# The last three attentions, the fp8 product and the last layer of a four-layer gated block: five stages become one, with a chain of steps for each batch

## The chip, the cores and the metric

The kernel runs on the 8 NeuronCores of one Trainium2 chip. Each core computes two of the 16 batches, without a word to the others. The metric is the device time in microseconds (us) of the slowest core. A core has five engines with a queue each: TensorE (PE; its weight loads are shown as PEld), VectorE (DVE), ScalarE (ACT), GpSimd (POOL) and SyncE (SP, which here issues DMAs and clears semaphores). Each queue is worked off in order.

## The reference

The block has four layers, and each layer an attention and a feed-forward part. Each part is added to x through a gate. The part that the change touches is the last attention of three and what stands between:

```python
# x: (16, 128, 128) = batches, tokens, features; ctx_1024: (16, 128, 128); 16 heads of 8
x = x + tanh(g_xattn[2]) * L2_xattn(layernorm(x), ctx_1024, ...)   # "third attention"
x = x + tanh(g_ffn[2])   * L2_ffn(layernorm(x), kernel, ...)       # "fp8 product"
x = x + tanh(g_xattn[3]) * L3_xattn(layernorm(x), ctx_1024, ...)   # own attention, last attention, dense layer
x = x + tanh(g_ffn[3])   * L3_ffn(layernorm(x), w1, b1, w2, b2)    # hidden layer of 512, in reduced precision

def L2_xattn(query, context, Wq, Wk, Wv, Wo):
    scores = einsum('bqhd,bkhd->bhqk', query @ Wq.T, context @ Wk.T) / sqrt(8)
    return (softmax(scores) over the values context @ Wv.T) @ Wo.T
def L2_ffn(x, kernel, input_scale, kernel_scale, bias):
    x_q = (bf16(x) / s_in).astype(float8_e4m3fn); k_q = (kernel / s_k).astype(float8_e4m3fn)
    return bf16((x_q @ k_q) * (s_in * s_k)) + bias
def L3_xattn(inputs, context_seq, ...):
    a = layernorm(inputs + relu(mha(inputs, masked=True) @ Wo1 + bo1), g1, b1)
    c = 2 * relu(mha(context_seq keys and values, queries from a) @ Wo2 + bo2); c = layernorm(c, g2, b2)
    return layernorm(c + relu(c @ Wf + bf), g3, b3)
def L3_ffn(x, w1, b1, w2, b2):
    hq = float_quantize(relu(x @ w1.T + b1), 4, 3)                 # and w2 likewise
    return float_quantize(hq @ float_quantize(w2, 4, 3).T + b2, 5, 10)
```

## The kernel before, in words

The kernel is ten stages, one behind the other: `attention0`, `experts0`, `attention` (second), `router1`, `experts1`, `attention` (third), `fp8_product`, `attention` on its own keys, `attention` (last) and `last_layer`. Each stage is a function that writes the program of each engine as a list of instructions with semaphore waits, in an order set by hand. A stage takes one of two memory regions, P and Q, in turn, and its semaphores are cleared by SyncE once the next stage has started (`Stage.enter`, `Stage.clear`). X (in the profile `pack_first`) holds the residual, Y the result inside the fourth layer, LT the transposed input of the projections. PSUM has eight banks of 512 fp32 columns.

One call of `attention` works on its two batches b = 0, 1 as follows. The steps are named as the prediction names them.

- Raw turn (L1330): TensorE transposes the input, ScalarE copies it to LT (L1449), TensorE multiplies by Wq (L1245, and by Wk, L1247, with own keys). VectorE takes mean and variance meanwhile (L474 to L478), and GpSimd the root of the variance (L486), which is applied later.
- Strips: ScalarE writes the rounded high part of the queries (L1420), VectorE the low part (L1484). TensorE brings them into strips (L1259), four groups of heads, and the strips are copied to `Qs` (L1433 and L1493, for batch 0 in halves on ScalarE and VectorE). With own keys the same happens for the keys (L1488, L1259, L1436, L1496).
- Scores (L1278): two halves, each in a pair of banks; batch 0 and 1 use the same two pairs, `pair = (c.P[:, 0:2, :], c.P[:, 2:4, :])`. With the causal mask, `seed` (L1271) first puts the mask into the pair by two matmuls of 512 columns. VectorE takes the negative maxima of each half (L1500).
- Maxima: TensorE brings queries and maxima into strips again (L1259), copied to `Qn` by ScalarE for batch 0 (L1460) and VectorE for batch 1 (L1539).
- Weights (L1299): scores again, transposed and with the maximum taken off, in the same pairs; ScalarE takes the exponential of each bank (L1440) into `PrT`.
- Sums (L1307): values times weights, with a row for the total; copied to `OS` (L1545; L1547 and L1466 for batch 1), turned (L1316), divided by the total (L1506, L1508), turned back (L1321, copy L1445), multiplied by Wo (L1325) and added (L1517, or L1520 with L1524 or L1526).

`keep_warm(c, pe, n, bank)` issues n matmuls of zeros by zeros of 512 columns (L385), "fillers" below. The list `FILL` says how many stand at each of 14 places of an attention, `FILL_OWN` the same for the one with own keys:

```python
FILL = (0, 1, 6, 3, 6, 2, 3, 2, 0, 1, 0, 0, 2, 2)
FILL_OWN = (0, 1, 3, 1, 3, 0, 0, 1, 0, 0, 0, 0, 2, 2)
```

`fp8_product` rounds the normalised input of both batches to the fp8 grid by nine VectorE operations on 256 columns (`fp8_round`, L1591 to L1607), transposes (L1952), multiplies (L1957), scales (L1967) and adds (L1941, L1944). `last_layer` normalises (L427, L431, L440), multiplies by Wf (L2020), turns back (L2024), adds (L2058), normalises and adds twice (L409 to L437, L2064, L2070), turns (L445), multiplies by w1 (L2031) and w2 (L2036), and writes X (L2081), again with both batches in one instruction where it can.

## Time and profile before

| what | value |
|---|---|
| three timed runs, slowest core | 223.88, 241.7, 241.7 us (median 241.7) |
| the profiled execution, its own time | 224.16 us |
| its span, core 4 (the slowest; the others 219.5 to 221.0) | 221.4 us |
| PE / PEld / DVE / ACT / POOL busy, share of the span | 92% / 68% / 57% / 39% / 25% |
| granted TensorE clock, mean of each core | 0.996 to 0.999 |
| the stage before writes X of batch 0, from which the third attention starts | 129.48 us |
| instructions | 4445 |

The span runs from the first to the last instruction of the core. The profiled execution's own time is 2.8 us longer than its span. A PE that is busy 92% is not doing useful work 92% of the time: the fillers are counted as busy.

### The profile page before, as it was taken

How to read it: one execution, taken by the hardware profiler on the slowest of the kernel's cores; microseconds unless marked ns; L12 is line 12 of the kernel's file. 1: busy time of each engine (PE TensorE's matmuls, PEld its weight loads, DVE VectorE, ACT ScalarE, POOL GpSimd, SP SyncE). 2: the span in 40 equal slices, each digit the busy share in tenths (PEclk: the TensorE clock that was granted, in tenths of full speed). 3: DMA queues.
4: the chain of work that ended last, by engine and by line, in shares of the span. 5: the costliest groups of instructions: out<-in, count | busy, mean ns of one | idle time of the engine just before them, and what ended most of it. 6: DMA issues, size and time to landing. Idle time of an engine off the chain costs nothing.

```text
span 221.4 us, 4445 instructions; the slowest of 8 cores (219.5 to 221.4 us)
## 1 busy us (share of the span) xinstructions
PE 204.3 (92%) x1703; PEld 150.7 (68%) x1721; DVE 126.4 (57%) x400; ACT 86.3 (39%) x233; POOL 55.0 (25%) x85
## 2 busy tenths in 40 slices
PE   0799979899999999999999999999999999999992
PEld 0677668699999667649978866764476655675451
DVE  1269993578855666457486245547565166627433
ACT  2029995472324324413442312440344523261110
POOL 1200439587894100021020010002330002001510
PEclk9999999999999999999999999999999999999999
DMA  6999999500000069850000000000000000000000
GB/s 190 273 282 303 346 324 342 183 0 3 1 1 3 0 207 349 252 192 0 0 4 1 3 0 0 3 0 3 0 0 0 3 3 0 0 3 0 1 0 24
DMA packets 3908, 18.27 MB, mean 83 GB/s; under 512 B 816, under 2 KB 1200, under 8 KB 3248
## 3 DMA queue, kind: packets, MB, share of 16 engines
q1 hardware_dynamic: 3744, 16.88, 24.4%
q0 software_dynamic: 144, 1.11, 1.6%
q8 instruction: 13, 0.21, 0.4%
q14 instruction: 7, 0.06, 0.1%
HBM read 17.86 MB, written 0.13 MB: 81 GB/s over the span
## 4 chain that ended last, share of the span: by engine, by line
PE 74%; DVE 12%; POOL 5%; issue 4%; DMA 2%; ACT 1%; POOLq 0%; DVEq 0%; ACTq 0%
PE P L385 13%; PE P L1307 6%; PE P L1054 5%; PE P L1299 4%; PE P L1278 4%; PE P L1259 4%; PE P L1039 3%; PE P L1041 3%; PE P L1040 3%; PE P L675 3%; POOL experts_ew_low L357 2%; PE P L697 2%; PE P L685 2%; PE P L1784 2%; PE P L1806 2%
## 5 line engine op out<-in xcount | busy, mean ns | idle before, releaser
L385 PE MATMUL P<-zeros 128*128 128x512 bf16 x205 | 54.1, 380 | 0.8 <-ACT attn_Qs L1433 0.2
L385 PEld LDWEIGHTS P<-zeros 128*128 128x128 bf16 x221 | 20.6, 100 | 15.3
L1500 DVE TENSOR_REDUCE attn_q_strips<-P 128x8 fp32r<-128x1024 f32 x16 | 19.6, 1225 | 6.1 <-PE P L1278 5.9
L1440 ACT ACTIVATE attn_PrT<-P 128x512 f32<-128x512 f32 x32 | 17.1, 597 | 10.4 <-PE P L1299 10.3
L486 POOL TENSOR_TENSOR rstd<-attn_ve,minus_half 128x1 f32<-128x1 f32 x8 | 4.6, 577 | 59.1 <-DVE attn_ve L478 59.1
L1095 ACT ACTIVATE experts_gelu<-P 128x256 f32<-128x256 f32 (+1 forms) x24 | 9.0, 383 | 14.8 <-PE P L1041 10.8
L357 POOL TENSOR_TENSOR experts_ew_low<-ew,experts_ew_high 128x704 fp32r<-128x704 f32 x8 | 14.1, 1760 | 0.6
L1039 PE MATMUL P<-experts_x_high,experts_ew_high 128*128 128x256 f32 (+1 forms) x48 | 14.1, 293 | 0.0
L486 POOL TENSOR_TENSOR rstd<-attn_in_ve,minus_half 128x1 f32<-128x1 f32 x8 | 4.4, 551 | 38.7 <-DVE attn_in_ve L478 38.5
L1307 PE MATMUL P<-attn_PrT,V 128*9 128x128 f32 x256 | 13.6, 273 | 0.0
L1041 PE MATMUL P<-experts_x_low,experts_ew_high 128*128 128x256 f32 (+1 forms) x48 | 13.5, 282 | 0.0
L1040 PE MATMUL P<-experts_x_high,experts_ew_low 128*128 128x256 f32 (+1 forms) x48 | 13.5, 281 | 0.0
L1115 DVE TENSOR_TENSOR experts_hidden<-P,experts_gelu 128x256 f32<-128x256 f32 (+1 forms) x24 | 9.8, 421 | 6.3 <-ACT experts_gelu L1095 6.3
L796 ACT ACTIVATE attn_probs<-attn_probs,attn_minus_max 128x128 f32<-128x128 f32 x32 | 12.5, 404 | 0.0
L1054 PE MATMUL P<-ew,experts_hidden 128*128 128x128 f32 (+1 forms) x96 | 11.9, 275 | 0.1
L1278 PEld LDWEIGHTS P<-Ks,attn_Qs 32*128 32x128 f32 x128 | 8.4, 185 | 4.7 <-issue 1.7
L1054 PEld LDWEIGHTS P<-ew,experts_hidden 128*128 128x128 f32 (+1 forms) x96 | 11.3, 191 | 0.3 <-issue 0.3
L1299 PEld LDWEIGHTS P<-attn_Qn,Ks 32*128 32x128 f32 x128 | 8.3, 185 | 4.5 <-issue 4.3
L1307 PEld LDWEIGHTS P<-attn_PrT,V 128*9 128x9 f32 x256 | 10.0, 90 | 1.8
L1299 PE MATMUL P<-attn_Qn,Ks 32*128 32x128 f32 x128 | 10.6, 283 | 0.8 <-issue 0.8
L1259 PE MATMUL P<-pack_ones,attn_q_strips 128*128 128x128 f32 x64 | 11.1, 296 | 0.2 <-DVE attn_q_strips L1484 0.2
L1259 PEld LDWEIGHTS P<-pack_ones,attn_q_strips 128*128 128x128 f32 x64 | 9.0, 190 | 3.4 <-issue 1.5
(296 smaller groups left out, 421.8 us busy)
## 6 DMA issues: line engine op xcount, KB each, us to landing
ew<-in_ew SPq DMA_DIRECT2D x8, 544.0 KB, 23.6
ew<-in_ew SPq DMA_DIRECT2D x1, 4096.0 KB, 16.4
pack_router<-in_router SPq DMA_DIRECT2D x1, 1360.0 KB, 27.1
router_pack_expert_bias<-in_expert_bias SPq DMA_DIRECT2D x1, 1280.0 KB, 19.8
pack_ones<-in_ones POOLq DMA_DIRECT2D x1, 1088.0 KB, 13.2
pack_attention<-in_attention SPq DMA_DIRECT2D x1, 1024.0 KB, 19.0
pack_rows<-in_rows SPq DMA_DIRECT2D x1, 861.0 KB, 11.2
pack_last<-in_last SPq DMA_DIRECT2D x1, 576.0 KB, 27.8
```

Source lines behind the costliest of these rows:

```text
L357: g.tensor_tensor(c.ew_low[e % RING][:, :], w, high[:, :].bitcast(F32), ALU.subtract).then_inc(c.split_done, 1)
L385: pe.matmul(bank, c.warm[:, 0:128], c.warm[:, :], start=True, stop=True)
L1039: pe.matmul(dst, wh, xh[:, :], start=True, stop=False)
L1040: pe.matmul(dst, wl, xh[:, :], start=False, stop=False)
L1041: last = pe.matmul(dst, wh, xl[:, :], start=False, stop=True)
L1054: last = pe.matmul(down_bank(e)[:, toks(b)], Hd[e % 2][0:rows(f), f, toks(b)], w[0:rows(f), e, at:at + 128], start=(f == 0), stop=(f == LAST))
L1259: last = pe.matmul(dst, tile[:, g, :, :, :].rearrange("p j r d -> p (j r d)"), c.identr[:, :], start=True, stop=True)
L1278: last = pe.matmul(pair[n][:, k, toks(g)], Qs[b][rows, g, :], Ks[rows, g, toks(b)], start=not causal, stop=True, skip_group_check=causal)
L1299: last = pe.matmul(pair[n][:, k, toks(g)], Ks[rows, g, toks(b)], Qn[b][rows, g, :], start=not causal, stop=True, skip_group_check=causal)
L1307: last = pe.matmul(SUM(b, g)[32 * j:32 * j + DK + 1, :], V[:, b, 4 * g + j, :], PrT[b][j][:, g, :], start=True, stop=True)
L1440: s.activation(PrT[b][j][:, :, :].rearrange("p g q -> p (g q)"), pair[j // 2][:, j % 2, :], ACT.Exp).then_inc(exp_done, 1)
L1500: v.tensor_reduce(T[b][:, :, 2 * n:2 * n + 2, 3, 0].rearrange("p g j -> p j g"), pair[n].rearrange("p j (g k) -> p j g k", g=4), AX.X, ALU ...
```

## The change

The third attention, the fp8 product, the attention on its own keys, the last attention and the last layer become one stage, `chain`. What each step computes stays the same. What changes is:

- Semaphores are kept for each batch, and each step is a small function of the batch (and, for the attentions, of a = 2, 3, 4, and of the half n). The order of the calls on each engine is written out, so that a step of one batch can stand between two steps of the other, also across the old stages.
- The norms, the fp8 rounding, the product, the dense layer and the hidden layer are done for one batch at a time, with half the columns for each instruction and twice the instructions.
- A table `HOME` gives a PSUM bank or pair of banks to each step, batch and attention, in place of the fixed pairs. Where the two banks of a pair are not neighbours, the scores' maximum is two instructions (in `HOME` as it stands, they always are neighbours).
- The first query and key strips are copied whole by ScalarE. Sums are copied whole, by ScalarE. The mask's `seed` stands behind the wait for the strips.
- Of the fillers between 129.48 us and the end 72 are left of 151. Those in front of the first raw turn belong to the stage before and stay.
- A tile in region P may be used from `st.passed` on, when the stage before has left it.

The core of the diff:

```diff
+    def beside(self, region):
+        at = [self.c.regions[region][0]]
...
+    def passed(self, eng):
+        eng.wait_ge(self.c.cleared, self.index)
...
-        third = attention(c, 2, "Q")
-        product = fp8_product(c)
-        own = attention(c, 3, "Q", own_keys=True, causal=True, finish="relu_add")
-        fourth = attention(c, 4, "P", finish="relu_twice")
-        last = last_layer(c, out)
+        rest = chain(c, out)
...
+HOME = {
+    "raw": ((1, 7), (7, 2), (1, 7),),
...
+    "scores1": (((1, 2), (3, 4)), ((4, 5), (1, 2)), ((1, 2), (5, 6)),),
...
+        def scores(a, b, n):
+            pe.wait_ge(qs_done[b], a - 1)
+            if a == 3:
+                pe.wait_ge(ks_done[b], 1)
+            banks, Ks = pair(f"scores{n}", a, b), c.Ks[a - 1]
+            if a == 3:
+                seed(banks, 0)
+            for g in range(4):
+                for k in range(2):
+                    rows = strip(2 * n + k)
+                    last = pe.matmul(banks[:, k, toks(g)], Qs[b][rows, g, :], Ks[rows, g, toks(b)],
+                                     start=a != 3, stop=True, skip_group_check=a == 3)
+            last.then_inc(s_full[n][b], 1)
...
+        def strips(a, b):
+            act.wait_ge(z_full[b], a - 1)
+            s.copy(Qs[b][:, :, :].rearrange("p g q -> p (g q)"), bank("strips", a, b)).then_inc(qs_done[b], 1)
...
+        def sums(a, b):
+            act.wait_ge(o_full[b], 2 * (a - 1))
+            s.copy(OS[b][:, :], bank("sums", a, b)).then_inc(o_taken[b], 1)
...
+        def product_normal(b):
+            normal(b, 2, c.xb).then_inc(xb_done[b], 1)
+
+        def rounding(b):
+            dve.wait_ge(xb_done[b], 1)
+            fp8_round(c, dve, xq[:, b, :], c.xb[:, b, :], c.rscales[:, 0:1], [work[:, b, i, :] for i in range(5)], step[b]).then_inc(q8_done[b], 1)
...
+        finish(2, 1)
+        product_moments(1)
+        st.passed(dve)
+        product_normal(0)
+        rounding(0)
+        product_normal(1)
+        rounding(1)
+        product(0)
+        entry(3, 0)
+        product(1)
...
+        turn(3, 0)
+        sums(3, 1, 0)
+        turn_back(3, 0)
+        sums(3, 1, 1)
+        result(3, 0)
```

How it moves the instructions is shown at three places. The first is VectorE's queue in the fp8 product. Before, `xb` is the normalised input and `fp80_work` the scratch of the rounding, 256 columns for both batches:

```order
L427 TENSOR_SCALAR xb<-pack_first,attn1_mv_221,rstd 128x128
L1591 TENSOR_SCALAR fp80_work_230<-xb,rscales 128x256
L1593 TENSOR_SCALAR fp80_work_230<-fp80_work_230 128x256
L1594 TENSOR_TENSOR fp80_work_230<-fp80_work_230 128x256
L1596 TENSOR_SCALAR fp80_work_230<-fp80_work_230 128x256
L1598 TENSOR_SCALAR fp80_work_230<-fp80_work_230 128x256
L1600 TENSOR_TENSOR fp80_work_230<-fp80_work_230 128x256
L1602 TENSOR_SCALAR fp80_work_230<-fp80_work_230 128x256
L1604 TENSOR_TENSOR fp80_work_230<-fp80_work_230 128x256
L1607 TENSOR_TENSOR fp80_xq_223<-fp80_work_230 128x256
L1941 TENSOR_TENSOR fp80_yb_226<-fp80_y_225,bias2 128x256
L1944 SCALAR_TENSOR_TENSOR pack_first<-fp80_yb_226,pack_rows,pack_first 128x128 x2
```

After, from the last operation of batch 0's rounding on (`chain0_work`, 128 columns):

```order
L1598 TENSOR_TENSOR chain0_xq_224<-chain0_work_228 128x128
L2520 TENSOR_SCALAR xb<-pack_first,chain0_mv_216,rstd 128x128
L1582 TENSOR_SCALAR chain0_work_228<-xb,rscales 128x128
L1584 TENSOR_SCALAR chain0_work_228<-chain0_work_228 128x128
L1585 TENSOR_TENSOR chain0_work_228<-chain0_work_228 128x128
L1587 TENSOR_SCALAR chain0_work_228<-chain0_work_228 128x128
L1589 TENSOR_SCALAR chain0_work_228<-chain0_work_228 128x128
L1591 TENSOR_TENSOR chain0_work_228<-chain0_work_228 128x128
L1593 TENSOR_SCALAR chain0_work_228<-chain0_work_228 128x128
L1595 TENSOR_TENSOR chain0_work_228<-chain0_work_228 128x128
L1598 TENSOR_TENSOR chain0_xq_224<-chain0_work_228 128x128
L2593 TENSOR_TENSOR chain0_yb_227<-chain0_y8_226,bias2 128x128
```

The nine operations of one batch stand twice, and the addition of batch 0's product (`chain0_yb`) comes behind the rounding of batch 1.

The second is TensorE's queue at the first scores of the attention on its own keys. L1259 brings queries and keys into strips, L1271 adds the mask, L1278 are the scores. Before:

```order
L385 MATMUL P<-zeros 128x512 x3
L1259 MATMUL P<-pack_ones,attn2_q_strips0_231 128x128 x4
L1259 MATMUL P<-pack_ones,attn2_k_strips0_233 128x128 x4
L385 MATMUL P<-zeros 128x512
L1271 MATMUL P<-later,identb 128x512 x2
L1278 MATMUL P<-Ks3,attn2_Qs0_235 128x128 x8
L1259 MATMUL P<-pack_ones,attn2_q_strips1_232 128x128 x4
L1259 MATMUL P<-pack_ones,attn2_k_strips1_234 128x128 x4
L1271 MATMUL P<-later,identb 128x512 x2
L1278 MATMUL P<-Ks3,attn2_Qs0_235 128x128 x8
```

After (L2067 strips, L2086 and L2090, L2094 the projections, L2074 the mask, L2116 the scores):

```order
L2067 MATMUL P<-pack_ones,chain0_k_strips0_218 128x128 x4
L2067 MATMUL P<-pack_ones,chain0_q_strips0_193 128x128 x4
L2086 MATMUL P<-pack_attention,LT 128x128
L2094 MATMUL P<-pack_attention,LT 128x128
L2090 MATMUL P<-pack_attention,LT 128x128
L2074 MATMUL P<-later,identb 128x512 x2
L2116 MATMUL P<-Ks3,chain0_Qs0_195 128x128 x8
L2067 MATMUL P<-pack_ones,chain0_q_strips1_194 128x128 x4
L2067 MATMUL P<-pack_ones,chain0_k_strips1_219 128x128 x4
L2074 MATMUL P<-later,identb 128x512 x2
L2116 MATMUL P<-Ks3,chain0_Qs0_195 128x128 x8
```

The mask's matmuls stand in both right ahead of the scores, but before they were ahead of the wait for the strips and now are behind it. Batch 1's projections stand now between batch 0's strips and batch 0's scores, in place of a filler.

The third is TensorE's queue in the last layer. Before, `attn3_ONT1` is batch 1's part of the last attention, and L445, L2020, L2024, L2031 and L2036 are the steps of the layer:

```order
L1325 MATMUL P<-pack_attention,attn3_ONT1_283 128x128
L385 MATMUL P<-zeros 128x512 x12
L445 MATMUL P<-pack_first,xn 128x128 x2
L385 MATMUL P<-zeros 128x512 x2
L2020 MATMUL P<-LT,pack_last 128x256
L385 MATMUL P<-zeros 128x512 x3
L2024 MATMUL P<-pack_first,last0_fT_303 128x128 x2
L385 MATMUL P<-zeros 128x512 x25
L445 MATMUL P<-pack_first,xn 128x128 x2
L385 MATMUL P<-zeros 128x512 x3
L2031 MATMUL P<-LT,pack_last 128x256 x4
L2036 MATMUL P<-w2q,last0_hq_306 128x128 x8
```

After, where L2171, L2175 and L2179 are the first three of these steps for one batch, and L2183 is the turn ahead of the hidden layer:

```order
L2171 MATMUL P<-pack_first,xn 128x128
L2159 MATMUL P<-pack_attention,chain0_ONT1_214 128x128
L2175 MATMUL P<-LT,pack_last 128x128
L376 MATMUL P<-zeros 128x512
L2179 MATMUL P<-pack_first,chain0_fT_231 128x128
L376 MATMUL P<-zeros 128x512 x5
L2171 MATMUL P<-pack_first,xn 128x128
L376 MATMUL P<-zeros 128x512
L2175 MATMUL P<-LT,pack_last 128x128
L2179 MATMUL P<-pack_first,chain0_fT_231 128x128
L376 MATMUL P<-zeros 128x512 x5
L2183 MATMUL P<-pack_first,xn 128x128
```

Batch 0's steps of the layer now stand ahead of batch 1's last product of the attention (`chain0_ONT1`), and the 25 fillers in one place have become groups of five and of one between the steps of the two batches.

## Rows read from the trace of the kernel before

**Rows 1.** The page's part 4, by engine, share of the span

```profile
...
PE 74%; DVE 12%; POOL 5%; issue 4%; DMA 2%; ACT 1%; POOLq 0%; DVEq 0%; ACTq 0%
...
```

**Rows 2.** Busy us (x instructions) per engine, granted clock; stretch, length first

```profile
...
129.48:149.87 20.39, 19.87 (x192) 13.75 (x195) 10.61 (x22) 7.72 (x17) 1.10 (x2) 1.00 0.00 1
149.87:157.86 7.99, 7.76 (x39) 3.32 (x38) 5.44 (x20) 1.13 (x3) 1.85 (x8) 1.00 0.01 2
157.86:180.66 22.80, 22.39 (x207) 14.73 (x209) 11.85 (x27) 10.26 (x24) 2.97 (x6) 1.00 0.00 1
180.66:202.08 21.42, 20.48 (x193) 13.77 (x195) 11.68 (x26) 8.07 (x19) 1.12 (x2) 1.00 0.01 2
202.08:218.04 15.96, 14.70 (x71) 7.40 (x71) 8.30 (x33) 2.42 (x6) 5.25 (x8) 1.00 0.00 1
218.04:221.40 3.36, 0.00 (x0) 0.00 (x0) 0.61 (x2) 0.00 (x0) 0.00 (x0) 0.94 0.13 39
sum 91.92, PE 85.20 PEld 52.98 DVE 48.49 ACT 29.60 POOL 12.28; mean PE 14.20 PEld 8.83 DVE 8.08 ACT 4.93 POOL 2.05
```

**Rows 3.** Groups by line, TensorE, 129.4 to 221.4: busy us, mean ns, idle

```profile
...
L385 PE MATMUL P<-zeros 128*128 128x512 bf16 x147 | 38.2, 380 | 0.5 <-ACT attn_Qs L1433 0.2
...
```

**Rows 4.** Timeline, third attention: start us, length us, engine, line

```profile
...
133.69 0.37 ACT L1433 CAST attn_Qs<-P 128x256 fp32r<-128x256 f32 x1 [1.38 <-PE P L1259]
...
139.19 0.59 ACT L1460 CAST attn_Qn<-P 128x512 fp32r<-128x512 f32 x1 [2.93 <-PE P L1259]
...
140.43 0.66 PE L1299 MATMUL P<-attn_Qn,Ks 32*128 32x128 f32 x8
...
144.22 2.06 ACT L1440 ACTIVATE attn_PrT<-P 128x512 f32<-128x512 f32 x4 [0.48 <-PE P L1299]
...
150.87 0.34 DVE L1517 SCALAR_TENSOR_TENSOR pack_first<-P,pack_rows,pack_first 128x128 f32<-128x128 f32 x1
...
```

**Rows 5.** Timeline, fp8 product

```profile
...
152.71 0.35 DVE L427 TENSOR_SCALAR xb<-pack_first,attn_mv,rstd 128x128 bf16<-128x128 f32 x1 [0.51 <-POOL rstd L486]
153.09 0.35 DVE L1591 TENSOR_SCALAR fp_work<-xb,rscales 128x256 f32<-128x256 bf16 x1
...
155.42 0.43 DVE L1607 TENSOR_TENSOR fp_xq<-fp_work 128x256 bf16<-128x256 f32 x1
...
157.86 0.61 DVE L1944 SCALAR_TENSOR_TENSOR pack_first<-fp_yb,pack_rows,pack_first 128x128 f32<-128x128 bf16 x2
...
```

**Rows 6.** Timeline, VectorE, rounding of the weights in the router's stage

```profile
...
104.70 0.29 DVE L1591 TENSOR_SCALAR router_work<-kern,rscales 128x128 f32<-128x128 bf16 x1
...
106.29 0.29 DVE L1607 TENSOR_TENSOR kq<-router_work 128x128 bf16<-128x128 f32 x1
...
```

**Rows 7.** Timeline, attention on its own keys

```profile
...
171.19 0.61 PE L1271 MATMUL P<-later,identb 128*128 128x512 bf16 x2
...
172.43 1.08 ACT L1440 ACTIVATE attn_PrT<-P 128x512 f32<-128x512 f32 x2 [0.88 <-PE P L1299]
...
177.78 1.26 PE L1316 MATMUL P<-pack_first,attn_OS 128*128 128x128 f32 x8
...
181.69 0.29 DVE L1524 SCALAR_TENSOR_TENSOR Y<-attn_t_out,XN 128x128 f32<-128x128 f32 x1
...
```

**Rows 8.** Timeline, end of the last attention and last layer

```profile
...
203.28 0.23 DVE L1526 TENSOR_SCALAR Y<-attn_t_out 128x128 f32<-128x128 f32 x1
...
208.09 5.56 PE L385 MATMUL P<-zeros 128*128 128x512 bf16 x24
208.29 0.42 DVE L2058 TENSOR_TENSOR Y<-P,XN 128x256 f32<-128x256 f32 x1 [2.49 <-PE P L2024]
...
218.04 0.61 DVE L2081 SCALAR_TENSOR_TENSOR pack_first<-last_y,pack_rows,pack_first 128x128 f32<-128x128 f16 x2
...
```

**Rows 9.** Timeline, TensorE, start of the kernel

```profile
...
7.48 1.91 PE L675 MATMUL P<-pack_first,attn_pack_Lx 128*128 128x256 f32 x4
...
14.74 1.13 PE L675 MATMUL P<-pack_first,attn_pack_Lx 128*128 128x256 f32 x4
...
```

More of the change, by code:

```diff
@@ L284, in _ @@
                 routed.on_sync(sp)
-                third.on_sync(sp)
-                product.on_sync(sp)
-                own.on_sync(sp)
-                fourth.on_sync(sp)
-                last.on_sync(sp)
+                rest.on_sync(sp)
             @block.gpsimd
@@ L1907, in experts1 @@
     return run
-def fp8_product(c):
+HOME = {
+    "raw": ((1, 7), (7, 2), (1, 7),),
+    "queries": ((1, 7), (6, 2), (1, 7),),
+    "strips": ((1, 7), (6, 2), (1, 7),),
+    "scores1": (((1, 2), (3, 4)), ((4, 5), (1, 2)), ((1, 2), (5, 6)),),
+    "scores0": (((5, 6), (1, 2)), ((6, 7), (5, 6)), ((3, 4), (1, 2)),),
+    "maxima": ((7, 1), (7, 5), (7, 5),),
+    "weights0": (((6, 7), (1, 2)), ((1, 2), (2, 3)), ((1, 2), (6, 7)),),
+    "weights1": (((4, 5), (3, 4)), ((3, 4), (4, 5)), ((3, 4), (2, 3)),),
+    "sums": ((7, 1), (1, 2), (1, 7),),
+    "turn": ((7, 1), (1, 7), (1, 7),),
+    "result": ((7, 1), (1, 7), (1, 7),),
+    "rounded": ((1, 1),),
+    "product": ((1, 1),),
+    "keys": (None, (7, 7),),
+    "values": (None, (1, 3),),
+    "key_strips": (None, (7, 1),),
+    "normal": ((1, 1),),
+    "first": ((1, 1),),
+    "first_back": ((1, 1),),
+    "normal_last": ((1, 1),),
+    "hidden0": ((1, 7),),
+    "hidden1": ((7, 1),),
+    "second": ((6, 7),),
+}
@@ new lines, in chain, with pair @@
+        later = st.beside("P")
+        both = lambda n: [sem(f"{n}{b}") for b in range(B)]
+        halves = lambda n: [both(f"{n}_{k}_") for k in range(2)]
+        at = lambda step, a, b: HOME[step][a - 2][b]
+        bank = lambda step, a, b: c.bank[at(step, a, b)]
+        def pair(step, a, b):
+            low, high = at(step, a, b)
+            return c.P[:, low:high + 1:high - low, :]
+        T = [sb(f"q_strips{b}", [128, 4, 4, 4, DK], F32R) for b in range(B)]
+        Qs = [sb(f"Qs{b}", [128, 4, 128], F32R) for b in range(B)]
```

813 lines of the change are left out of this document (651 added, 162 removed).

## The prediction

> **What bounds the kernel now.** I read first the chain that ended last [rows 1]. TensorE carries 74% of it, which would say that TensorE bounds the kernel. The groups by line [rows 3] correct this: from 129.4 us on, 147 records are matmuls on a tile of zeros that only keep the engine busy (151 stand in the program, 4 records are missing). They start about (5.56 - 0.38) / 23 = 0.225 us apart [rows 8], so 151 of them fill some 34 of the 88.9 us between 129.48 and the last write of X, the second of the pair from 218.04 on, at 218.34 [rows 8]. They stand where nothing else could be done. So this part of the kernel is bound by the latency of one chain of steps, which passes from engine to engine.
>
> The table by stretch [rows 2] shows the same per engine. The five stretches are the third attention, the fp8 product, the attention on its own keys, the last attention and the last layer, cut where VectorE starts to write batch 0's result. VectorE is busy 48.5 us of 91.9 and ScalarE 29.6. The third thing to see is how close the two batches run: batch 1 ends the third attention at 150.87, 1.0 us behind batch 0 [rows 2, 4]; in the two others the distance is 1.0 and 1.2 us [rows 2, 7, 8]. Each stage starts both batches together, each therefore waits for the same engine at the same time, and in the thin parts (product, last layer) no engine has anything else to do.
>
> Everything ahead of 129.48 us is left as it is, and so is the tail of 3.36 us with the two stores [rows 2]. The profiled execution took 224.16 us, 2.8 us more than its span. I make the sum against it. It lies beside the lowest of the three timed runs (223.88); the other two took 241.7, which is the median. My forecast is for an execution like the profiled one.
>
> **The change, part by part.** I followed the new order by hand from 129.48: each step starts when its engine has finished the step ahead and when its input is there, at the distance that the same two steps show in this trace. The times that I give for the new kernel are such estimates, on the scale of this trace.
>
> *Third attention.* Four things move. The first query strips are copied whole by ScalarE (0.59 us, as the copy of the maxima at 139.19) instead of in halves (0.37) [rows 4]: 0.2 us later. The first weights followed the start of the copy of the maxima by 1.24 us (139.19 to 140.43), though the copy takes 0.59; three fillers stood between. With 0.1 us from the copy's end to the matmul that is 0.5 us to win. The second half of the weights now has banks of its own, so nothing waits for the exponentials to free the pair; the exponentials of batch 1 ended at 144.22 + 2.06 = 146.28 [rows 4], and I get 145.3. Last, the copies of the sums are whole and both on ScalarE behind all exponentials, where before batch 0's was VectorE's: I take 0.1 us lost for batch 1, since batch 0's copy (0.59) is done before batch 1's sums are. Result: batch 0 writes X at 149.0 and batch 1 at 149.9, **0.9 and 0.95 us** earlier.
>
> *Product.* Rounding took both batches at once, 153.09 to 155.42 from the first to the last of nine operations [rows 5]. The same nine operations on one batch's width stand in the trace too, for the weights: 104.70 to 106.29, so 1.6 us [rows 6]. Per batch it is 0.38 (normalise) + 1.6 + 0.3 (last operation) = 2.3 us, and VectorE has it twice. Batch 0 can start at 151.05, when its root is there, where before rounding waited for batch 1's normalisation at 152.71 [rows 5]. Batch 0 is rounded at 153.4 (2.5 us earlier), batch 1 at 155.65 (0.25 earlier). But VectorE's queue has batch 0's addition behind batch 1's rounding, so batch 0's X is written at 155.95: the lead is **1.9 us**. Batch 1's is written at 158.0 against 158.2 before: of its 0.95 us, 0.75 are given back, and **0.2** stay. SyncE has nothing here: the stage is entered as before, and the wait for the freed region is met some 15 us earlier.
>
> *Attention on its own keys.* The additions of the mask (two 128x512 matmuls, 0.61 us from the start of the first to the end of the second, 0.43 in the queue [rows 7]) were issued ahead of the waits; now they stand behind them. That puts 0.43 us into the path at the first scores and again at the first weights, 0.9 us for batch 0. The key strips and query strips come one after another through ScalarE: 0.2 us. Against this: the exponentials of batch 0 ended at 172.43 + 1.08 = 173.5 but its sums were turned only at 177.78 [rows 7], because both of batch 1's weights and all sums stood ahead on TensorE. In the new order the turn stands behind the weights of batch 1 alone: 3.0 us after the exponentials instead of 4.3, and no pair of banks is waited for (some 1.7 us over scores and weights). Together 1.1 lost and 3.0 won: 20.9 us for batch 0 instead of 22.8, its Y at 176.8 (before 180.66, **3.85 us** earlier). Batch 1 is held more often behind batch 0's steps. I get its Y at 180.1, **1.6 us** before 181.69.
>
> *Last attention.* Batch 0's raw turn and queries now run while batch 1 is still being finished. One hold counts: the low parts of batch 0's queries wait behind batch 1's finish in VectorE's queue, 0.9 us. For batch 0 I get 19.9 us instead of 21.4, for batch 1 19.7 instead of 21.6, with the same early turn as above. Y at 196.7 and 199.8, **5.4 and 3.5 us** earlier than 202.08 and 203.28.
>
> *Last layer.* Before, both batches go through it together, 203.28 to 208.29 up to the sum behind the first product and 10.05 us from there to the last X at 218.34 [rows 8], and TensorE's 25 fillers show that every engine waits for the next. Each step now carries half the columns. The first stretch loses 0.3 (copy of the turn), 0.45 (product) and 0.2 (its output), and gets 0.35 for a wait behind batch 0's moments on VectorE: 4.4 us. The second loses half of each pair of statistics, roots, additions and normalisations (1.5 us) and half of eight hidden passes, four output products and the final pair (1.25 us): 7.3 us. What now could hide is batch 0's share, which fits into batch 1's waits. X of batch 1 is written at 199.8 + 4.4 + 7.3 = 211.5, **6.8 us** before 218.34.
>
> *Sum for batch 1, which sets the end:* 0.95 - 0.75 + 1.4 + 1.9 + 3.3 = 6.8 us. **224.16 - 6.8 = 217.4 us**, 3% less.
>
> The fillers are cut from 151 to 72. If they only stood in idle time, that costs nothing; their cover is needed for TensorE's clock, which is a rival below.
>
> **Rivals.**
>
> *The schedule wins more.* A floor comes from TensorE: 88.9 - 34 for fillers leaves 55 us of work and gaps, and 72 fillers are 16 us, so 71 us would do, and the end would be 18 us earlier (206 us). A single batch without any hold takes, by the same distances, 16.6 + 6.4 + 18.6 + 17.0 + 11.4 = 70 us, and batch 1 runs 2.5 to 3 us behind: 73 us, 208 us in all. My walk has 82, so 9 us are holds between the batches. If half of what I hold is too long, it ends at 213. Against it speaks that engine queues are in order.
>
> *The queues hold each other.* Some 30 steps of one batch now stand behind a step of the other, among them the two named on VectorE and batch 0's hidden layer behind batch 1's last normalisation. If each such place costs 0.12 us more than I gave it, 3.6 us go and the time is 221, within 2% of before. The same time comes out if the interleaving does not do what it says, batch 1 being moved back by whatever batch 0 gains; the product, where 0.75 us is given back, is that in small. For it speaks that mistakes in such a walk add up on one side.
>
> *TensorE's clock falls: slower than before.* With 79 fillers fewer, gaps open: I get 1.1 us ahead of batch 0's turn in the product and about a third of the last 12 us. After the 7 us without TensorE work at the start of the kernel, four matmuls of one kind took 1.91 us and the same four 1.13 us some seven microseconds later [rows 9], a factor of 1.7. The 55 us of real work lie on the path for about 70% of their time, 39 us. At the lower level each such microsecond costs about 0.7 more. To be slower by 2% (228.6) the gain and another 4.5 us must be eaten, 11.3 us, so 16 us of path work, some 24 us of the new stage's 82, would have to run slow. Everywhere in this part of the trace the granted clock is 1.00, the level of 2.4 GHz, also from 202.08 to 218.04, where TensorE is busy 14.7 of 16 us; only behind the last matmul it is 0.94 [rows 2]. A gap of 1.1 us is far shorter than the 7 us of the start, which speaks against it. With a fall in the last 12 us alone, some 4 us of path work, it would be 220.
>
> The Trainium skill (TensorE: Matmul & The Clock Gate, "What's actually happening") says that the throttled clock is the default and that activity releases it, so less filler work is a danger by that rule; it is the rule behind this rival. The slow first matmuls agree with it, and no row of this trace shows such a fall in the middle of the work.
>
> **How the numbers follow.** A measurement of this kernel tells about 2% from no change, so between 219.4 and 228.4 it is the same as before. The walk as forecast (215 to 219.4): 0.54. More won (206 to 215, most near 213): 0.16. Holds that add up, or batches that push each other back (219.4 to 225): 0.22. Clock: 0.08, of which 0.06 slower by over 2% and 0.02 in between. So faster 0.70, same 0.24, slower 0.06. The range 213 to 222.5 leaves out the outer part of each rival, about 2 in 10.
>
> **What would show it.** In the profile after, the new stage should begin at 129.5 and batch 0's and 1's X and Y be written at 149.0/149.9, 156/158, 176.8/180.1, 196.7/199.8 and 210.5/211.5. The distance between the batches should grow from 1 to 2 or 3 us. Each stage's difference from these tells which step was wrong: the third attention should win little, the last layer most. The mask additions should come right behind the end of the strip copies. The granted clock should stay at 1.00. The forecast is wrong if waits on VectorE for the other batch's steps add up to more than 4 us, if batch 0's lead is gone when batch 1 ends, or if matmuls of one kind become longer late in the stage.

## The result and the profile after

The changed kernel takes **216.3 us** in the median of its comparable runs (215.97, 216.31, 216.40) against 223.47 and 223.88 for the kernel before: a ratio of **0.967** (95% interval 0.964 to 0.970), 3.3% faster. Runs in which cores of one die showed a much lower clock than the others (241.7 us before, 230.75 after) are left out. The profiled execution took 215.97 us, its slowest core, core 0, 214.2 us from the first to the last instruction.

The chain that ended last on that core (page, part 4) has a little less TensorE and more ScalarE than [rows 1]:

```profile
PE 70%; DVE 13%; POOL 5%; issue 5%; ACT 4%; DMA 2%; POOLq 0%; ACTq 0%; DVEq 0%
```

The cores have to be looked at first. In the kernel before all eight had a granted clock of 0.996 to 0.999. After (span, mean granted clock; the four cores left out have 211.3 to 212.6 us at 1.000):

```profile
core 0: 214.2 us, clock 0.976
core 1: 212.2 us, clock 1.000
...
core 3: 214.1 us, clock 0.976
...
core 7: 212.7 us, clock 0.995
```

Cores 0 and 3 are the slowest and are the ones with the lower clock. So the stages are read on core 1, where nothing disturbs them, and then on core 0. Core 1, cut where VectorE writes batch 0's result, as in [rows 2] (stretch, its length, busy us and instructions of PE, PEld, DVE, ACT, POOL, granted clock, DMA share, GB/s):

```profile
128.98:147.25 18.27, 16.76 (x180) 11.11 (x178) 8.85 (x19) 8.58 (x18) 1.60 (x7) 1.00 0.00 1
147.25:153.88 6.63, 4.95 (x24) 2.21 (x24) 6.18 (x29) 0.90 (x3) 1.23 (x3) 1.00 0.00 0
153.88:175.11 21.23, 20.70 (x199) 13.61 (x199) 9.23 (x20) 12.09 (x27) 4.04 (x8) 1.00 0.01 2
175.11:194.15 19.04, 17.40 (x181) 11.71 (x182) 9.86 (x23) 8.85 (x19) 1.95 (x4) 1.00 0.01 2
194.15:208.34 14.19, 10.77 (x56) 5.70 (x56) 10.03 (x40) 3.61 (x11) 4.21 (x8) 1.00 0.00 1
```

Every stage is shorter than in [rows 2]: 18.3 us for 20.4, 6.6 for 8.0, 21.2 for 22.8, 19.0 for 21.4, 14.2 for 16.0. From the stage before's write of X, with which the third attention starts, to the start of the last write of X the chain takes 80.26 us (128.98 to 209.24). It took 88.83 (129.48 to 218.31; [rows 8] show the last two writes as one row, and the prediction put the second at 218.34). That is 8.6 us less. Core 0 differs in one row alone:

```profile
127.92:149.21 21.29, 19.97 (x178) 13.32 (x178) 8.85 (x20) 8.58 (x18) 1.60 (x7) 0.76 0.00 1
```

Its third attention takes 21.3 us, 3.0 more, and its chain 83.27. TensorE alone in steps of 2 us (length, busy us and instructions, granted clock, DMA) shows why, first core 0, then core 1:

```profile
134.00:136.00 2.00, 1.61 (x28) 0.99 0.00 0
136.00:138.00 2.00, 1.75 (x10) 0.50 0.00 0
138.00:140.00 2.00, 2.00 (x20) 0.50 0.04 8
...
144.00:146.00 2.00, 2.00 (x34) 0.50 0.00 0
146.00:148.00 2.00, 1.90 (x23) 0.95 0.00 0
```

```profile
134.00:136.00 2.00, 2.00 (x31) 1.00 0.00 0
136.00:138.00 2.00, 1.61 (x23) 1.00 0.00 0
138.00:140.00 2.00, 1.59 (x23) 1.00 0.03 8
```

On core 0 the clock falls to 0.50, the lower of its two levels (1.2 GHz), at 136.0 and comes back at 146.2. From 132.5 us on TensorE had run the four halves of the scores (32-row products) with one filler among them, and stood idle 0.39 us. Core 1 ran the same instructions 1 us later and kept 1.00. In the kernel before eight fillers stood between the first half (134.26) and the last (139.08):

```profile
134.85 0.39 PE L385 MATMUL P<-zeros 128*128 128x512 bf16 x1
...
136.16 1.47 PE L385 MATMUL P<-zeros 128*128 128x512 bf16 x5
...
138.15 0.60 PE L385 MATMUL P<-zeros 128*128 128x512 bf16 x2
```

The timelines after show the price (start, length). Core 0, then core 1:

```profile
140.15 1.88 PE L2143 MATMUL P<-chain_PrT,V 128*9 128x128 f32 x16
141.96 1.14 PE L2133 MATMUL P<-chain_Qn,Ks 32*128 32x128 f32 x16
```

```profile
134.77 0.66 PE L2116 MATMUL P<-Ks,chain_Qs 32*128 32x128 f32 x8
135.36 0.39 PE L376 MATMUL P<-zeros 128*128 128x512 bf16 x1
135.68 0.69 PE L2116 MATMUL P<-Ks,chain_Qs 32*128 32x128 f32 x16
136.76 0.66 PE L2067 MATMUL P<-pack_ones,chain_q_strips 128*128 128x128 f32 x4 [0.39 <-DVE chain_q_strips L2544]
...
139.93 1.05 PE L2143 MATMUL P<-chain_PrT,V 128*9 128x128 f32 x16 [0.25 <-ACT chain_PrT L2390]
140.91 0.69 PE L2133 MATMUL P<-chain_Qn,Ks 32*128 32x128 f32 x16
141.53 1.05 PE L2143 MATMUL P<-chain_PrT,V 128*9 128x128 f32 x16
```

At clock 1.00 sixteen sums take 1.05 us, at 0.50 they take 1.88. The same rows show something the forecast did not have. Two halves issued one behind the other (sixteen products over 32 rows) take 0.69 us, when one half of eight takes 0.66, as it did in [rows 4]. The halves use different strips of 32 rows (`strip(2 * n + k)` in the diff).

The places of the other steps on core 1, VectorE (answering to [rows 5 to 8]):

```profile
149.65 0.29 DVE L1582 TENSOR_SCALAR chain_work<-xb,rscales 128x128 f32<-128x128 bf16 x1
...
153.42 0.29 DVE L1598 TENSOR_TENSOR chain_xq<-chain_work 128x128 bf16<-128x128 f32 x1
153.63 0.22 DVE L2593 TENSOR_TENSOR chain_yb<-chain_y,bias 128x128 bf16<-128x128 bf16 x1
153.88 0.35 DVE L2595 SCALAR_TENSOR_TENSOR pack_first<-chain_yb,pack_rows,pack_first 128x128 f32<-128x128 bf16 x1
...
155.67 0.43 DVE L2595 SCALAR_TENSOR_TENSOR pack_first<-chain_yb,pack_rows,pack_first 128x128 f32<-128x128 bf16 x1
...
178.22 0.29 DVE L2576 SCALAR_TENSOR_TENSOR Y<-chain_t_out,XN 128x128 f32<-128x128 f32 x1
...
197.20 0.23 DVE L2578 TENSOR_SCALAR Y<-chain_t_out 128x128 f32<-128x128 f32 x1
...
209.24 0.35 DVE L2647 SCALAR_TENSOR_TENSOR pack_first<-chain_y,pack_rows,pack_first 128x128 f32<-128x128 f16 x1
```

Batch 0's addition in the product (153.63) does stand behind all of batch 1's rounding, as forecast. The distance between the batches is 1.0, 1.8, 3.1 and 3.05 us at the ends of the four stages, and 0.9 at the last write.

### The profile page after: what moved, and what is told of

The parts are those of the page before. It is cut to its first block, busy times and chain, and to the rows that moved or that the text cites. A ratio compares the mean times of both kernels' runs of the same rounds, so it can differ in the third digit from the quotient of the medians.

```text
span 214.2 us, 4318 instructions; the slowest of 8 cores (211.3 to 214.2 us)
## 1 busy us (share of the span) xinstructions
PE 191.0 (89%) x1637; PEld 143.4 (67%) x1652; DVE 123.1 (57%) x406; ACT 90.8 (42%) x244; POOL 55.3 (26%) x89
## 3 DMA queue, kind: packets, MB, share of 16 engines
q0 software_dynamic: 144, 1.11, 1.6%
## 4 chain that ended last, share of the span: by engine, by line
PE 70%; DVE 13%; POOL 5%; issue 5%; ACT 4%; DMA 2%; POOLq 0%; ACTq 0%; DVEq 0%
PE P L376 9%; PE P L2143 6%; PE P L1045 5%; PE P L2067 3%; PE P L1030 3%; PE P L1032 3%; PE P L1031 3%; POOL experts_ew_low L348 3%; PE P L2133 2%; DVE chain_q_strips L2544 2%; PE P L666 2%; PE P L688 2%; PE P L1775 2%; PE P L676 2%; PE P L1797 2%
## 5 line engine op out<-in xcount | busy, mean ns | idle before, releaser
L376 PE MATMUL P<-zeros 128*128 128x512 bf16 x130 | 36.0, 384 | 0.8 <-issue 0.4
L1999 POOL TENSOR_TENSOR rstd<-chain_ve,minus_half 128x1 f32<-128x1 f32 x14 | 7.8, 559 | 60.3 <-DVE chain_ve L2505 60.2
L2544 DVE TENSOR_REDUCE chain_q_strips<-P 128x8 fp32r<-128x1024 f32 x12 | 14.2, 1222 | 3.9 <-PE P L2116 3.9
L2390 ACT ACTIVATE chain_PrT<-P 128x512 f32<-128x512 f32 x24 | 12.7, 599 | 7.8 <-PE P L2133 7.7
L1030 PE MATMUL P<-experts_x_high,experts_ew_high 128*128 128x256 f32 (+1 forms) x48 | 14.1, 294 | 0.0
L2143 PE MATMUL P<-chain_PrT,V 128*9 128x128 f32 x192 | 13.6, 315 | 0.1
L2143 PEld LDWEIGHTS P<-chain_PrT,V 128*9 128x9 f32 x192 | 9.0, 101 | 3.2 <-ACT chain_PrT L2390 0.5
L2067 PE MATMUL P<-pack_ones,chain_q_strips 128*128 128x128 f32 x48 | 8.7, 306 | 1.4 <-DVE chain_q_strips L2544 1.1
L1030 PEld LDWEIGHTS P<-experts_x_high,experts_ew_high 128*128 128x128 f32 (+1 forms) x48 | 8.7, 180 | 0.3 <-DVE experts_x_low L1096 0.3
L2067 PEld LDWEIGHTS P<-pack_ones,chain_q_strips 128*128 128x128 f32 x48 | 7.0, 206 | 2.9 <-DVE chain_q_strips L2531 0.9
L1031 PEld LDWEIGHTS P<-experts_x_high,experts_ew_low 128*128 128x128 f32 (+1 forms) x48 | 8.6, 180 | 0.0
L1032 PEld LDWEIGHTS P<-experts_x_low,experts_ew_high 128*128 128x128 f32 (+1 forms) x48 | 8.6, 179 | 0.0
## 6 DMA issues: line engine op xcount, KB each, us to landing
ew<-in_ew SPq DMA_DIRECT2D x8, 544.0 KB, 23.4
```

What stands on the lines that cost most here:

```text
L376: pe.matmul(bank, c.warm[:, 0:128], c.warm[:, :], start=True, stop=True)
L1030: pe.matmul(dst, wh, xh[:, :], start=True, stop=False)
L1031: pe.matmul(dst, wl, xh[:, :], start=False, stop=False)
L1032: last = pe.matmul(dst, wh, xl[:, :], start=False, stop=True)
L2067: last = pe.matmul(dst[:, toks(g)], tile[:, g, :, :, :].rearrange("p j r d -> p (j r d)"), c.identr[:, :], start=True, stop=True)
L2143: last = pe.matmul(bank("sums", a, b)[32 * j:32 * j + DK + 1, toks(g)], c.V[a - 1][:, b, 4 * g + j, :], PrT[b][j][:, g, :], start=True, st ...
```

## The experiments

Each kernel is the changed one with the edit shown. The measure is the chain as above, from the stage before's write of X to the last write of X: 80.26 us on a core at clock 1.00, 83.27 on one that fell. A ratio is to the kernel before, run on the same chip.

**The changed kernel again.** 

> The changed kernel as it is, so that the runs beside it have it on the same chip. Theory A (the fall of TensorE's clock in the third attention comes from what TensorE does there): about 216.3 us, granted clock 0.976 on two or more cores, the fall between about 136 and 146 us, those cores 1.5 to 3 us longer than the ones at 1.00. Rival (it came from the chip or the moment): another chip shows 1.00 on all cores and about 214.7 us.

215.98 us, ratio 0.963 (0.961 to 0.964). Five cores had a chain of 80.26 us; cores 1, 2 and 7 fell and had 83.27, 83.29 and 83.26. They had come into the stage at 127.37, 127.73 and 127.96 us, the other five at 128.46 to 129.75. So the fall is no matter of one execution: by their mean clock 2 to 4 cores fell in each comparable execution of this run, and 2 to 5 in those above. The cores run the same instructions, and in this execution those that fell came in first. But arrival alone does not decide. In the run with the lead held (below), which leaves the third attention as it is, core 7 came in at 127.83 and kept 1.00, while core 1 came in at 128.60 and fell. What decides which core falls stays open.

**Five fillers more.** 

> Five more 128-column fillers in the third attention: two for one ahead of scores(2,1,1), one between its halves, two ahead of maxima(2,0), four for three behind. Nothing is left out. Theory A (TensorE's clock falls there because 32-row products and short gaps took the place of the fillers that ran there before): clock 1.00 on all cores, the long third attention of 21.3 us goes back to 18.3 to 18.9, and the time is 1 to 2 us under the changed kernel, about 214.7. Rival B (the fall does not hang on these fillers): clock stays at 0.976 on two or more cores and the time rises by up to 5 x 0.06 = 0.3 us, 216.3 to 216.6.

```
         scores(2, 0, 0)
-        keep_warm(c, pe, 1, idle)
+        keep_warm(c, pe, 2, idle)
         scores(2, 1, 1)
+        keep_warm(c, pe, 1, idle)
...
+        keep_warm(c, pe, 2, idle)
         maxima(2, 0)
-        keep_warm(c, pe, 3, idle)
+        keep_warm(c, pe, 4, idle)
```

216.28 us, ratio 0.964 (0.962 to 0.967). A filler has 512 columns, not 128 as I wrote, and takes 0.21 us, so the 0.3 us of rival B was 1.05. Six of eight cores stayed at 1.00, with a chain of 81.4 us: the edit cost them 1.13. That is not the fillers' time alone, since one of them stands between the two halves of batch 1's scores, which then run one after the other (the second half, core 0):

```profile
136.62 0.66 PE L2116 MATMUL P<-Ks,chain_Qs 32*128 32x128 f32 x8 [0.25 <-issue]
```

The two cores that fell had 83.0. Falls came about as often as before (on 2 to 4 cores of each execution) but were shorter, from 136.8 to 140.2 us on core 2. So theory A missed in that the clock did not stay at 1.00, and what these fillers brought they cost again.

**Fillers in the gaps.** 

> Two more fillers in the third attention, each where TensorE of the changed kernel stands idle: one ahead of maxima(2,0) (idle 0.38 us there) and one ahead of sums(2,0,0) (0.25 us). A filler takes 0.21 us. Nothing is left out. Theory A (TensorE's clock falls to 0.50 in that stage on the cores that come in early, because too little of its work there counts, and each fall costs 3.0 us): two fillers raise it on some or all cores at 0 to 0.2 us; with all cores at 1.00 the time is 214.6 to 214.9. Rival B (two are too few): the same two or three cores at 0.976 and 216.0 to 216.4.

```
+        keep_warm(c, pe, 1, idle)
         maxima(2, 0)
...
         maxima(2, 1)
+        keep_warm(c, pe, 1, idle)
         sums(2, 0, 0)
```

215.50 us, ratio 0.962 (0.959 to 0.966). Seven cores had 80.24 to 80.28 us, so the two fillers cost nothing; core 4 fell and had 82.85. Both sides were half right: in the comparable executions one or two cores fell, fewer than before, not none.

**No fillers.** 

> All 72 fillers of the chain from the third attention on are taken out; they compute nothing that is used. Theory A: TensorE's clock stands at 0.50 over most of the 80 us; the third attention alone lost 3.0 us by 10 us at that level, so 50 to 80 us of it cost 10 to 20 us: 226 to 236. Rival (the waits between the engines set the chain and TensorE's rate matters little outside the third attention): 1 to 4 us, 217 to 220.

238.03 us, ratio **1.063** (1.059 to 1.068): slower than the kernel before, and slower than my upper estimate. Core 0, TensorE by stretch:

```profile
129.31:149.88 20.57, 17.57 (x168) 0.75 0.00 1
...
156.49:188.18 31.69, 30.71 (x192) 0.58 0.00 1
188.18:212.53 24.35, 20.74 (x165) 0.65 0.00 1
212.53:228.43 15.90, 9.26 (x37) 0.68 0.00 1
```

The attention on its own keys goes from 21.2 to 31.7 us on this core. The cores differ widely here: on three it is 23.4 to 23.6 us, on one 34.8, and the chain is 94.8 to 103.6 us. So 72 fillers that compute nothing are worth 22 us, and the clock is part of this schedule.

**The halves apart.** 

> One filler of 0.21 us is put between the two halves of scores(2,1), weights(2,0) and weights(2,1) in the third attention. Nothing is left out. Theory H (halves issued back to back run in other 32-row strips at the same time, 16 products in 0.69 us where 8 alone take 0.66; the prediction charged each half 0.59): the x16 groups fall apart into two of 0.66, each pair takes 0.66 + 0.21 + 0.66, and the stage gets 1 to 2 us longer on cores at clock 1.00. Rival (TensorE is not what the stage waits for there): under 0.5 us. More fillers may also keep the clock up, so the stage is read on cores at 1.00.

```
         weights(2, 1, 0)
+        keep_warm(c, pe, 1, idle)
         pe.wait_ge(exp_done[1][0], 2)
         weights(2, 1, 1)
```

220.1 and 220.6 us, ratio 0.982 (0.976 to 0.989). The diff shows one of the three places. In the profile five cores had a chain of 86.6 us and a mean clock of 0.969 over their span, a longer fall than before (136.3 to 150.0 us on core 0) although fillers were added; why stays open. On core 1, at 1.00:

```profile
142.03 0.66 PE L2133 MATMUL P<-chain_Qn,Ks 32*128 32x128 f32 x8
142.63 0.39 PE L376 MATMUL P<-zeros 128*128 128x512 bf16 x1
142.95 0.66 PE L2133 MATMUL P<-chain_Qn,Ks 32*128 32x128 f32 x8
143.54 2.36 PE L2143 MATMUL P<-chain_PrT,V 128*9 128x128 f32 x48
```

The pair takes 1.51 us up to the sums, where together it took 0.62 (140.91 to 141.53): 0.89 more, of which 0.32 are the filler. So the overlap is real and saves about a whole half. The stage got 0.69 us longer, less than the 1 to 2 I wrote, since only part of this lies on the path.

**The mask's seeds early.** 

> In the own attention the mask's seeds stand ahead of the wait for Qs (behind that for Ks) and ahead of the wait for the normal Q. Nothing is left out. The prediction charged 0.43 us for each of two seeds behind its wait: by that the own attention, 22.5 us for batch 1 from the product's end, shortens by up to 0.86 us. Rival: VectorE's four maxima in a row set the stage's middle, so only the seed ahead of batch 0's first scores counts, 0.2 to 0.45 us. Rival: TensorE's row is held at a seed whose bank is not free, so the time is the same or up to 0.5 us longer.

```
         def scores(a, b, n):
-            pe.wait_ge(qs_done[b], a - 1)
             if a == 3:
                 pe.wait_ge(ks_done[b], 1)
...
                 seed(banks, 0)
+            pe.wait_ge(qs_done[b], a - 1)
```

and the same in `weights`. 215.92 us, ratio 0.965 (0.962 to 0.968). The chain is 80.09 us on the cores at 1.00: **0.17** won, not 0.86. Counted from the stage's entry, the first scores of this attention start 0.18 us earlier and the first weights 0.17, so the seeds of the weights bring nothing of their own. The changed kernel shows why: TensorE is still at the last scores (from 164.12 us, core 1), and seed and weights follow without idle time, so there is no wait for the seed to run in:

```profile
164.71 0.60 PE L2074 MATMUL P<-later,identb 128*128 128x512 bf16 x2
165.25 0.66 PE L2133 MATMUL P<-chain_Qn,Ks 32*128 32x128 f32 x8
```

A version with the scores' seeds ahead of the wait for Ks too has no result: nothing in it orders such a seed behind ScalarE's read of the same bank.

**One rounding for both batches.** 

> The product's rounding to fp8 is one chain of VectorE over both batches (256 columns) again, behind batch 1's normal layout; the two fillers stretches around it are set to 19 and 1. Nothing is left out. The prediction's term: batch 0 gives up its lead of about 1.9 us in the product, batch 1 gains the 0.75 us that the two roundings in a row cost it. Theory P (batch 1 sets the end all the way): 0.5 to 0.75 us faster. Rival Q (batch 0's lead is what keeps VectorE and ScalarE free for batch 1 in the next attention, so both batches meeting there again costs more than is given back): 0.5 to 2 us slower.

217.6, 218.1 and 220.7 us, ratio 0.977 (0.969 to 0.985). The edit replaces the two calls by one over 256 columns:

```
         product_normal(0)
-        rounding(0)
         product_normal(1)
-        rounding(1)
+        rounding()
```

Rounding started its last operation earlier for batch 1 (4.57 us after its X against 5.16), yet its product's X was written later, 8.4 us against 7.4 (8.3 on most other cores). TensorE of core 4 shows why:

```profile
153.10 0.22 PE L2163 MATMUL P<-identb,chain_xq 128*128 128x128 bf16 x1 [1.13 <-DVE chain_xq L1598]
...
154.41 0.23 PE L2163 MATMUL P<-identb,chain_xq 128*128 128x128 bf16 x1 [0.24 <-ACT chain_y L2407]
```

Both batches' turn and product use bank 1, so batch 1 starts 1.31 us behind batch 0 whatever rounding does. In the changed kernel batch 1's turn comes 2.2 us behind batch 0's, and this costs nothing; here it is a new wait. Behind it the clock falls as well (TensorE in two stretches of the same core):

```profile
150.00:155.00 5.00, 3.09 (x15) 0.97 0.01 3
155.00:160.00 5.00, 5.00 (x27) 0.69 0.00 0
```

The gap ahead of batch 0's turn is 1.13 us behind 19 fillers; in the changed kernel it is 0.92 behind 12, and no core fell there. Six of the seven fillers behind batch 0's product are gone too, and which of the two brought the fall was not separated. Rival Q was right in its sign. The chain was 82.3 to 82.6 us on the five cores that had kept 1.00 up to there, 2.0 to 2.3 us more, of which 1 us is the product and the rest the next attention, in which the clock is low. It tells nothing of crowding, since at the end of the product batch 1 was 1.6 to 1.75 us behind batch 0 again (1.79 in the changed kernel).

**The lead held in the last layer.** 

> Batch 0 is held at the end of the fourth attention until batch 1's output product is next to it, on TensorE and on VectorE, so that both go through the last layer side by side as in the kernel before; all shapes, banks and half widths stay those of the changed kernel. Nothing is left out. Theory L (the largest term, 3.3 us of the last layer, comes from batch 0's lead, which lets batch 1 find the engines free): batch 1's last layer, 12.05 us, gets 1.5 to 3 us longer. Rival W (it comes from the steps' half width and their order): under 0.7 us longer.

```
         turn_back(4, 1)
+        result(4, 0)
+        result(4, 1)
         normal(0)
-        result(4, 1)
         first(0)
```

and the same order on VectorE. 220.75 us, ratio 0.986 (0.983 to 0.988). On five cores batch 1's last layer took 15.0 to 15.2 us in place of 12.04, on the other three 16.4 to 16.5. But the clock fell in it on every core; on core 2 3.5 us of it were at 0.50, after TensorE had stood idle 2.2 us. That leaves lead and clock mixed, hence the next two.

**Side by side, then with fillers.** 

> The last layer alone goes back to both batches side by side: each step for batch 0 and then batch 1 on TensorE, ScalarE and VectorE, half width kept, batch 1's small products on bank 4 in place of bank 1, fillers in the gaps so that TensorE's clock has work. Nothing is left out. Theory L (batch 0's lead gave the 3.0 us of the last layer): batch 1's part from its attention's end to its last addition, 12.05 us, goes to 14 to 15.1, and the chain rises by 2 to 3 us: 218 to 219.5. Rival W (shapes and order within a batch gave it): under 0.7 us longer, about 216.5. The run with the lead held but the order left was 3.1 us longer with a stretch at clock 0.50 in it, so this one is read on cores at 1.00.

```
-        normal(0)
-        first(0)
-        first_back(0)
-        normal(1)
-        first(1)
-        first_back(1)
+        normal(0)
+        normal(1)
+        first(0)
+        first(1)
+        first_back(0)
+        first_back(1)
```

(Fillers left out here; ScalarE and VectorE alike. Both results of the attention stand ahead of these steps as in the run above, and batch 1's steps use bank 4 in place of bank 1.)

221.83 us, ratio 0.989 (0.985 to 0.993). The clock fell on every core. On cores 0, 1 and 3 it fell in this gap (core 0):

```profile
207.81 0.48 PE L2183 MATMUL P<-pack_first,xn 128*128 128x128 f32 x1 [3.89 <-DVE xn L2520]
```

On the other five it had fallen before it. Batch 1's last layer took 16.9 to 18.3 us. Its first part, up to the write of X behind the dense layer, waits for no matmul at the lower clock on cores 0, 1 and 3: there it took 10.55 us, against 6.51 in the changed kernel.

The same with 25 fillers more. 

> The last layer side by side as in the run before this, with 25 more fillers where TensorE stood idle 0.9, 1.4 and 3.9 us there, since its clock fell to 0.50 behind the last of these gaps on every core. Nothing is left out. Theory L (the lead itself is worth about 3 us in the last layer): on cores at clock 1.00 throughout, batch 1's part, 12.05 us with the lead, is 14.5 to 15.5; the chain is then 83 to 84 us where the third attention stays at 1.00. Rival C (the loss in the run before was the clock's, the lead is worth little): 12.1 to 13 us, chain 80.6 to 81.6.

220.33 us, ratio 0.985 (0.982 to 0.988). Cores 0, 4 and 5 had 1.00 from start to end of the chain: 84.6 us, and batch 1's last layer **16.1**. Its first part is 10.55 us again, so the added fillers cost nothing, and its second is 5.54 as in the changed kernel. Rival C falls: taking the lead away costs 4.0 us with the clock held. But they are not all the lead's own. One row of VectorE (core 0):

```profile
204.66 0.29 DVE L2612 TENSOR_TENSOR Y<-P,XN 128x128 f32<-128x128 f32 x1 [1.11 <-POOL XN L2028]
```

GpSimd kept the order made for a lead, root of batch 0 ahead of batch 1's addition, which holds batch 1 for 1.11 us. And batch 1's gated step stands in VectorE's row behind batch 0's last normalisation, which waits for its root: VectorE is free at 207.06 and the step starts at 207.99, 0.9 us. Without these two places it would be 14.1, 2 us over the 12.04 (an estimate from these rows; no run took them away). The kernel before, with its own order, took 15.03 (203.28 to 218.31). So lead, order and half width together gave 3.0 us, and by this estimate 2 of them are the lead's; the third was not divided.

**Gap fillers and early seeds together, and one filler more.** The two edits above together. 

> The two gap fillers and the mask's seeds ahead of the waits together. Nothing is left out. Alone the first left seven cores at 80.26 us and one at 82.85, the second took 0.17 us off every core. If they add up: 80.1 us on the cores at clock 1.00, time 214.4 when none falls, 215.5 when one does. Rival: the arrival of a core in the stage decides the fall whatever the fillers, two or three cores fall again, 216.

And with this:

```
         scores(2, 0, 0)
-        keep_warm(c, pe, 1, idle)
+        keep_warm(c, pe, 2, idle)
         scores(2, 1, 1)
```

> As the one beside it, with a second filler ahead of scores(2,1,1), where VectorE's second reduction of scores still runs: the result is needed at 0.25 us after it is there. Nothing is left out. If the slack is real, it costs 0 to 0.2 us on each core and no core falls below 1.00: 214.5. Rival: it delays the first total of maxima by its whole 0.21 us and more, and a core falls all the same: 215.5 to 216.3.

The first: 214.3 to 215.8 us, ratio 0.959 (0.953 to 0.964), all eight cores of the profile at 80.07 to 80.14, though in other runs of it single cores fell again (0.984). The second: **214.5 us** (214.0 to 216.0), ratio 0.958 (0.952 to 0.964), 80.06 to 80.13 on all eight cores, and no core below 0.995 in any of its four runs. Its slowest and fastest core:

```profile
core 3: 211.1 us, clock 1.000
core 4: 212.7 us, clock 0.996
```

The effects add up, and the slack of 0.25 us was real: the third filler costs nothing. This version beats both kernels; against the changed one (216.0 to 216.4) it is some 1.5 us. The intervals of the ratios still overlap a little (0.952 to 0.964 against 0.964 to 0.970 and, for the changed kernel again, 0.961 to 0.964), so the traces carry this more than the times: 8 cores at 80.1 against 5 or 6 at 80.3 and 2 or 3 at 83.3.

## Why the prediction was right and wrong

Forecast were 217.4 us and a gain of 6.8 against the profiled execution; it gained 8.2 (224.16 to 215.97). The range (213 to 222.5) holds the time and "faster" held. That the time lies only 1.4 us under the forecast is in part luck. The steps won 1.8 us more than forecast, the clock took 3.0 back, 1.6 came from the slowest core's early arrival and 1.0 from outside the spans; the forecast had none of the last three.

The gain by batch 1's terms, on a core at 1.00 (each is the time from batch 1's write in one stage to its write in the next, before and after; the first from the entry at 129.48 and 128.98):

| term | forecast | measured |
|---|---|---|
| third attention | 0.95 | 2.11 (21.39 to 19.28) |
| product | -0.75 | -0.15 (7.26 to 7.41) |
| own attention | 1.4 | 1.01 (23.56 to 22.55) |
| last attention | 1.9 | 2.61 (21.59 to 18.98) |
| last layer | 3.3 | 2.99 (15.03 to 12.04) |
| sum | 6.8 | 8.57 |
| clock, on a core that falls | 0 | -3.0 |

From 221.4 to 214.2 in the span: 8.6 won, 3.0 given back, and 1.6 because the slowest core now is one that came into the stage at 127.92 instead of 129.48 us; the end behind the last write is the same within 0.1. Another 1.0 lies outside the spans (224.16 less 221.4 before, 215.97 less 214.2 after); no row shows its cause, and it stays open.

**The clock: the step that failed.** The prediction put the clock at nothing in its sum: "The granted clock should stay at 1.00", and fillers cut from 151 to 72 cost nothing where they stood in idle time. The runs showed 3.0 us for it on a core that falls (83.27 against 80.26), 22 us with no fillers at all, and nothing with three more fillers in the third attention. The rival had the mechanism and the wrong places: I looked at gaps, the 1.1 us in the product (0.92 measured) and the last 12 us, and both kept 1.00. It fell in the third attention, where TensorE was busy 16.8 of 18.3 us (core 1). I gave it 0.08 because [rows 2] showed 1.00 everywhere, but these rows are of a kernel with twice the fillers. The Trainium skill (TensorE: Matmul & The Clock Gate, "What's actually happening"), which the prediction cites, says too that what sets the clock runs on freely and is not reset when a kernel starts. By that rule the same program may fall on one core and not on the next, and cores 0 and 1 agree. The price was right in kind: a microsecond of path at the lower level cost 0.8 more (1.88 for 1.05).

**Third attention: mis-sized, 0.95 for 2.11.** I charged each half of scores and weights 0.59 us, as they ran before with fillers or a wait between them. Issued together they overlap. The halves kept apart made the stage 0.69 us longer, three fillers included, so the overlap explains at most 0.69 of the 1.16 us; the rest was not tested. The Trainium skill (TensorE: Matmul & The Clock Gate, "The mechanism") says that products in different 32-row strips of the array run at the same time; the rows agree, 0.69 us for 16 against 0.66 for 8. The last attention has such pairs again, which would account for its better result, but this was only read, not tried.

**Product: mis-sized, -0.75 for -0.15.** The nine steps took 1.6 us as forecast (149.65 to 151.24) and VectorE's queue held as forecast. But VectorE needed 2.18 us for a batch and not 2.3, and from the end of batch 1's rounding to its X it was 1.96 us (153.42 + 0.29 to 155.67) where I had 2.35. These two make up the 0.6. With the banks and fillers as they are, undoing the split (the joint rounding) gave nothing back.

**Own attention: near in size, with a wrong term in it.** The forecast won 1.4, it was 1.01. Batch 0's turn comes 3.3 us behind its exponentials on core 1 (168.17 to 171.46) where I had 3.0, so that part held. The term for the seeds was wrong: moving them gave 0.17, not 0.86. So other holds were larger than I had, and which ones was not tested; that the sum came near is luck.

**Last attention and last layer.** 1.9 and 3.3 forecast, 2.61 and 2.99 measured. With the lead taken away and the clock at 1.00 the last layer went to 16.1 us, 14.1 by the estimate without the two holds. So the lead, the cause forecast, gave most of it.

## What to carry to other kernels

Fillers are part of a schedule: before cutting them, ask for each stretch what real work keeps TensorE's clock up, and look at the granted clock of every core, since the slowest core sets the time and may be one that fell. Put them into idle time that the trace shows; there three cost nothing and brought 1.5 us with early seeds, while five more, some on the path and one between two halves that had overlapped, cost 1.1. A stagger between two batches pays where each step alone is thin, but every queue, GpSimd's too, and every shared bank has to be ordered for it, or against it.

## What the runs showed of the hardware that I had not expected

- Sixteen products over 32 rows in two halves one behind the other: 0.69 us; eight: 0.66. With a filler between: 0.66 each and 1.51 us in all, against 0.62 up to the next matmul.
- A clock fall with TensorE 80% busy (1.61 of 2 us) ahead of it on one core, and none with the same 1.61 of 2 us on another core in the same execution.
- Of eight cores with the same third attention in one execution, one that came in at 127.83 us kept 1.00 and one that came in at 128.60 fell.
- All 72 fillers gone: 238 us, granted clock 0.83 to 0.86 over the whole kernel.
